# Seven-product groups on eight cores: which products share a PSUM bank, and which engine does the additions

### What is the reference?

```python
xn = layernorm(x)                                   # x: 4 x 4096 x 1024, f32
q, k, v = split(xn @ Wqkv + bqkv)                   # rows of q and k divided by their norms
attn = (q * sum(k * v, axis=tokens)) @ Wout + bout
h = silu(xn @ w1.T * s1) * (xn @ w2.T * s2)         # 1024 -> 4096, weights are -1, 0, 1
h = gelu(h @ h1.T * sh1)                            # 4096 -> 4096
h = gelu(h @ h2.T * sh2)                            # 4096 -> 4096
return x + attn + h @ w3.T * s3                     # 4096 -> 1024
```

### What does the change do?

Products 1, 6, 7 and 4 of a group accumulate in one bank (two banks in turn), product 2 has a bank of its own, and 5 and 3 keep a pair. ScalarE copies the running sum out after product 1 (to `ta`), after 6 (to `tb`) and after 7 (to `tu`). Three additions on VectorE are left: products 2, 5 and 3, each onto one of the copies. Quarter 21 is read from PSUM. In a block's first group product 6 stands where product 2 stood, directly behind `thirds`, and product 2 behind product 5.

```diff
         def bank(k, G):
-            n = {1: 0, 2: 0, 6: 1, 7: 1, 4: 1}.get(k, 2 + G % 2)
+            n = {2: 2, 5: 3 + G % 2, 3: 3 + G % 2}.get(k, G % 2)
             return ps[:, n * 512:(n + 1) * 512]
...
             def group(G):                      # TensorE
...
-                else:
-                    if where(G - 1)[1] < 2:
-                        pe.wait_ge(s_g[11], result_count(G - 1))
+                elif g > 1:
+                    if where(G - 2)[1] < 2:
+                        pe.wait_ge(s_g[21], result_count(G - 2))
...
                 product(1, G, w, True)
                 if g > 0:
                     finish(G - 1)
                 else:
                     fourths(t, 15)
                     thirds(t, 15)
                     pe.wait_ge(s_a, G + 1)
-                    product(2, G, landed(pe, ("A12", t, g)), False)
+                    pe.wait_ge(s_S[2], G + 1)
+                    product(6, G, w, False)
                     pe.wait_ge(s_sil[21], unit_count(t, 15))
                     pe.wait_ge(s_h[21], unit_count(t, 15))
                 pe.wait_ge(s_S[1], G + 1)
                 if g > 1:
                     pe.wait_ge(s_c12, G - 1)
                 product(5, G, slot(RING.at[("S1", t, g)]), True)
-                pe.wait_ge(s_S[2], G + 1)
                 if g > 0:
-                    pe.wait_ge(s_c21, G)
-                product(6, G, w, True)
-                if g > 0:
+                    pe.wait_ge(s_S[2], G + 1)
                     pe.wait_ge(s_a, G + 1)
-                    product(2, G, landed(pe, ("A12", t, g)), False)
-                pe.wait_ge(s_b, G + 1)
+                    product(6, G, w, False)
+                    pe.wait_ge(s_c11, G)
+                product(2, G, landed(pe, ("A12", t, g)), True)
+                pe.wait_ge(s_k2, G + 1)
                 pe.wait_ge(s_S[3], G + 1)
                 product(7, G, slot(RING.at[("A21", t, g)]), False)
...
+            def copy_chain(dst, k, q, G, signal):          # ScalarE
...
+                ac.wait_ge(s_P[k], G + 1)
...
+                ac.activation(dst, bank(k, G), AF.Identity).then_inc(signal, 1)
...
                 if g > 0:
-                    rest(G - 1)
...
+                    results(G - 1, 22, tu[:, :], (s_c22, G))
+                    copy_chain(ta[:, :], 1, 11, G, s_a)
+                    results(G - 1, 21, bank(4, G - 1), (s_P[4], G))
                     results(G - 1, 12, tb[:, :], (s_c12, G))
-                results(G, 11, bank(1, G), (s_P[2], G + 1))
+                copy_chain(tb[:, :], 6, 12, G, s_k2)
+                results(G, 11, ta[:, :], (s_c11, G + 1))
+                copy_chain(tu[:, :], 7, 22, G, s_u3)
...
             def rest_22(G):                    # VectorE
-                ve.wait_ge(s_P[7], G + 1)
...
-                ve.tensor_tensor(tu[:, :], bank(7, G), ta[:, :], ALU.add).then_inc(s_u3, 1)
+                ve.wait_ge(s_P[5], G + 1)
                 ve.wait_ge(s_u3, G + 1)
                 ve.tensor_tensor(tu[:, :], bank(5, G), tu[:, :], ALU.add).then_inc(s_c22, 1)
...
             def rest_21_12(G):
-                ve.wait_ge(s_P[4], G + 1)
-                ve.tensor_tensor(ta[:, :], bank(4, G), ta[:, :], ALU.add).then_inc(s_c21, 1)
...
             def group(G):
...
-                ve.wait_ge(s_P[6], G + 1)
-                ve.wait_ge(s_a, G + 1)
...
-                ve.tensor_tensor(tb[:, :], bank(6, G), ta[:, :], ALU.add).then_inc(s_b, 1)
...
                 ve.tensor_tensor(a12, a12, a11, ALU.subtract).then_inc(s_S[4], 1)
...
+                ve.wait_ge(s_a, G + 1)
+                ve.tensor_tensor(ta[:, :], bank(2, G), ta[:, :], ALU.add).then_inc(s_c11, 1)
```

More of the change, by code:

```diff
@@ L285, in build_program @@
         s_T = {n: sem(f"s_T{n}") for n in range(1, 5)}
-        s_b, s_u3, s_c22, s_c21, s_c12 = sem("s_b"), sem("s_u3"), sem("s_c22"), sem("s_c21"), sem("s_c12")
+        s_k2, s_u3, s_c22, s_c11, s_c12 = sem("s_k2"), sem("s_u3"), sem("s_c22"), sem("s_c11"), sem("s_c12")
         s_y = {q: sem(f"s_y{q}") for q in (11, 12, 21, 22)}
@@ L655, in firsts @@
                         if u == 0:
-                            pe.wait_ge(s_y[11], y_count(last))
-                            pe.wait_ge(s_c21, last + 1)
-                        else:
-                            pe.wait_ge(s_c12, last + 1)
+                            pe.wait_ge(s_y[21], y_count(last))
+                        else:
+                            pe.wait_ge(s_c11, last + 1)
+                            pe.wait_ge(s_c12, last)
                     unit_product(w, 1, t, u)
@@ L665, in seconds @@
                     room(("second", 0, 0))
+                if t == 1 and u == 0:
+                    pe.wait_ge(s_c12, group_of(0, 2, 3) + 1)
                 if t == 0 and WO_TILES[u]:
@@ L786, in group @@
                     pe.wait_ge(s_h[21], unit_count(t, 14))
-                else:
-                    if where(G - 1)[1] < 2:
-                        pe.wait_ge(s_g[11], result_count(G - 1))
+                elif g > 1:
+                    if where(G - 2)[1] < 2:
+                        pe.wait_ge(s_g[21], result_count(G - 2))
                     else:
-                        pe.wait_ge(s_y[11], y_count(G - 1))
+                        pe.wait_ge(s_y[21], y_count(G - 2))
                 w = landed(pe, ("A11", t, g))
@@ L963, in gate @@
                 if t == 1:
-                    ac.wait_ge(s_y[21], 4)
+                    ac.wait_ge(s_y[11], 4)
                     ac.wait_ge(s_y[12], 4)
@@ L999, in results @@
                               scale=cst[:, col:col + 1]).then_inc(s_g[q], 1)
-            def rest(G):
-                results(G, 22, tu[:, :], (s_c22, G + 1))
-                results(G, 21, ta[:, :], (s_c21, G + 1))
+            def copy_chain(dst, k, q, G, signal):
+                t, g = divmod(G, NG)
+                ac.wait_ge(s_P[k], G + 1)
+                if g == 0:
+                    ac.wait_ge(s_sil[q], unit_count(t, 15))
+                elif where(G - 1)[1] < 2:
+                    ac.wait_ge(s_g[q], result_count(G - 1))
+                else:
+                    ac.wait_ge(s_y[q], y_count(G - 1))
+                ac.activation(dst, bank(k, G), AF.Identity).then_inc(signal, 1)
             def group(G):
-                t, layer, j = where(G)
-                g = G % NG
+                t, g = divmod(G, NG)
                 if g > 0:
-                    rest(G - 1)
[L1011 to L1017, removed]
-                    results(G - 1, 12, tb[:, :], (s_c12, G))
-                results(G, 11, bank(1, G), (s_P[2], G + 1))
+                    results(G - 1, 22, tu[:, :], (s_c22, G))
+                    copy_chain(ta[:, :], 1, 11, G, s_a)
+                    results(G - 1, 21, bank(4, G - 1), (s_P[4], G))
+                    results(G - 1, 12, tb[:, :], (s_c12, G))
+                copy_chain(tb[:, :], 6, 12, G, s_k2)
+                results(G, 11, ta[:, :], (s_c11, G + 1))
+                copy_chain(tu[:, :], 7, 22, G, s_u3)
+                if g == NG - 1:
+                    results(G, 22, tu[:, :], (s_c22, G + 1))
+                    results(G, 21, bank(4, G), (s_P[4], G + 1))
             for i in range(3):
@@ L1324, in rest_21_12 @@
             def rest_21_12(G):
-                ve.wait_ge(s_P[4], G + 1)
-                ve.tensor_tensor(ta[:, :], bank(4, G), ta[:, :], ALU.add).then_inc(s_c21, 1)
-                output(G, 21, ta[:, :], (s_c21, G + 1))
+                output(G, 21, bank(4, G), (s_P[4], G + 1))
                 ve.wait_ge(s_P[3], G + 1)
+                ve.wait_ge(s_k2, G + 1)
                 ve.tensor_tensor(tb[:, :], bank(3, G), tb[:, :], ALU.add).then_inc(s_c12, 1)
@@ L1388, in group @@
                 ve.tensor_tensor(a12, a12, a11, ALU.subtract).then_inc(s_S[4], 1)
-                output(G, 11, bank(1, G), (s_P[2], G + 1))
+                ve.wait_ge(s_a, G + 1)
+                ve.tensor_tensor(ta[:, :], bank(2, G), ta[:, :], ALU.add).then_inc(s_c11, 1)
+                output(G, 11, ta[:, :], (s_c11, G + 1))
                 if j == 0:
```

### What did one profiled run look like?

One profiled execution on the slowest core, in us unless ns is written; L12 is line 12 of the kernel. 1 busy time (PEld: TensorE's weight loads), 2 busy tenths in 40 slices (PEclk: granted clock), 3 DMA queues, 4 the chain that ended last, 5 costly groups with the idle time before them and its releaser, 6 DMA issues.

```text
span 2532.9 us, 33923 instructions; the slowest of 8 cores (2505.8 to 2532.9 us)
## 1 busy us (share of the span) xinstructions
PE 2482.9 (98%) x12015; PEld 1140.6 (45%) x12020; DVE 1211.0 (48%) x1538; ACT 555.0 (22%) x801; POOL 198.0 (8%) x378
## 2 busy tenths in 40 slices
PE   6899999999999999999999999999999999999999
PEld 4545444444444444444444444444444444444444
DVE  4733565676333335333335577763333453333354
ACT  4751133342111111111110055521111111111100
POOL 0000000000000000000000000000000000000000
PEclk9999988999999999999999999999999999999999
DMA  7732366865555545555458944455545555455475
GB/s 186 199 61 51 59 100 124 139 113 92 92 84 86 94 79 91 88 87 92 79 88 158 170 88 84 84 99 85 95 81 92 87 85 95 77 91 92 84 147 112
DMA packets 72881, 252.48 MB, mean 100 GB/s; under 512 B 8080, under 2 KB 8336, under 8 KB 72464
## 3 DMA queue, kind: packets, MB, share of 16 engines
q0 software_dynamic: 53712, 195.59, 46.9%
q1 hardware_dynamic: 19008, 54.72, 8.7%
HBM read 426.96 MB, written 18.87 MB: 176 GB/s over the span
## 4 chain that ended last, share of the span: by engine, by line
PE 93%; DVE 2%; issue 2%; DMA 1%; ACT 1%; DVEq 0%; POOL 0%; ACTq 0%; SPq 0%; POOLq 0%
PE ps L768 67%; PE ps L641 15%; PE ps L579 3%; PE ps L750 2%; PE ps L556 2%; PE ps L542 1%; PE ps L599 1%; DVE blk L1174 1%; DMA blk<-wkt 1%; DMA blk<-x_tm 1%; ACT blk L863 1%; PE ps L523 0%; PE ps L497 0%; PE ps L621 0%; DVE tb L1329 0%
## 5 line engine op out<-in xcount | busy, mean ns | idle before, releaser
L768 PE MATMUL ps<-blk,ring 128*128 128x512 f16 x8064 | 1742.6, 379 | 8.0 <-DVE tu L1319 3.2
L768 PEld LDWEIGHTS ps<-blk,ring 128*128 128x128 f16 x8064 | 787.8, 98 | 962.1 <-issue 12.2
L641 PE MATMUL ps<-blk,ring 128*128 128x512 f16 x1792 | 411.9, 394 | 3.0 <-DVE tu L1224 2.9
L641 PEld LDWEIGHTS ps<-blk,ring 128*128 128x128 f16 x1792 | 179.8, 100 | 231.7 <-issue 74.0
L388 POOL DMA_DIRECT2D ring<-h_t x256 | 135.2, 528 | 1402.7 <-PE ps L768 1247.3
L1378 DVE TENSOR_TENSOR tb<-ps,ta 128x512 f32<-128x512 f32 x72 | 49.8, 691 | 400.9 <-PE ps L768 400.5
L1388 DVE TENSOR_TENSOR ring<-ring 128x2048 f16<-128x2048 f16 x72 | 88.2, 1225 | 177.0 <-PE ps L768 177.0
L998 ACT ACTIVATE blk<-ps,cst 128x512 f16<-128x512 f32 x64 | 44.0, 687 | 549.9 <-PE ps L768 549.9
L1329 DVE TENSOR_TENSOR tb<-ps,tb 128x512 f32<-128x512 f32 x72 | 49.8, 691 | 188.8 <-PE ps L768 188.6
L998 ACT ACTIVATE blk<-ta,cst 128x512 f16<-128x512 f32 x64 | 46.2, 722 | 336.3 <-DVE ta L1326 336.3
L1174 DVE TENSOR_TENSOR blk<-blk 128x2048 f16<-128x2048 f16 x96 | 113.4, 1219 | 4.8 <-ACT blk L998 3.7
(11 more groups left out here) (102 smaller groups left out, 1314.1 us busy)
## 6 DMA issues: line engine op xcount, KB each, us to landing
ring<-h_t POOLq DMA_DIRECT2D x256, 512.0 KB, 6.2
ring<-w_t POOLq DMA_DIRECT2D x96, 512.0 KB, 10.0
blk<-x_tm SPq DMA_DIRECT2D x32, 512.0 KB, 6.5
blk<-x_fm SPq DMA_DIRECT2D x16, 512.0 KB, 8.8
part_fm<-blk SPq DMA_DIRECT2D x16, 512.0 KB, 5.4
blk<-part_fm SPq DMA_DIRECT2D x32, 256.0 KB, 20.9
out_fm<-blk SPq DMA_DIRECT2D x32, 256.0 KB, 8.3
ring<-wqkv_t POOLq DMA_DIRECT2D x8, 512.0 KB, 14.9
```

The source lines that it names most:

```text
L641: m = pe.matmul(out, left, right, start=(k in (1, 2, 5) and c == 0), stop=(c == 3), skip_group_check=k not in (1, 2, 5))
L768: m = pe.matmul(bank(k, G), w[:, kc * 128:(kc + 1) * 128], chunk(OPERAND[layer][k], kc), start=(first and kc == 0), stop=(kc == 15), skip_ ...
```

### How fast was the old version?

| | |
|---|---|
| median of 3 runs | 2535.07 us |
| profiled execution: its own time / span of its slowest core | 2534.4 / 2532.9 us |
| TensorE busy | 2482.9 us (98% of the span) |
| VectorE busy | 1211.0 us (48%) |
| ScalarE busy | 555.0 us (22%) |
| GpSimd busy | 198.0 us (8%) |
| chain of waits that ended last, TensorE's share | 93% |
| of it line 768, the products of the groups | 67% |

### Did it help?

Run time went up by 0.77%.

The changed kernel takes 2547.79 us against 2534.45 us, medians of 18 runs each, which is 13.3 us or 0.5% more. The ratio on record is 1.0077, 95% interval 1.0039 to 1.0115; it is not the ratio of these medians (1.0053). The executions of either kernel lie mostly on two levels some 24 us apart, 6 of 18 on the lower one before and 2 of 18 after, so that this ratio overstates the change: on the upper level the medians are 2534.6 and 2546.5 us, on the lower 2509.0 and 2522.9. The two profiled executions are alike and differ by 11.8 us (2534.4 and 2546.19, spans 2532.9 and 2544.4 us).

What follows compares the result with a forecast made beforehand. The prediction took the groups to be bound by TensorE, with only 8.0 us of waits in them. It summed 2535.1 + 12.3 - 2.8 = 2544.6 us and predicted 2544.5 us, range 2527 to 2556.

Steps and rivals of the forecast that it cites:

- The wait: First group of each block: product 6 waits some 6.2 us for the second weight sum, 12.3 us together.
- The steady groups: Groups after a block's first: additions off the path, copies of about 0.60 us hidden, the same 24.2 us per group.
- The rival that a copy comes late in every group: Every group: ScalarE's copy late, 0.75 us in each of 72 groups, 54 us, about 2600 us; slower by over 2%, chance 0.04.
- What is given back: First group of each block: product 7 no longer waits for the addition of line 1378, 2.8 us less in both.
- The end of a block: No term of its own; after product 7's copy the next product 1 was said to stand between, lasting 3.5 us.
- 2535.1 + 12.3 - 2.8: Whole kernel: 2535.1 us plus product 6's waits less product 7's former waits gives 2544.6 us, 0.4% more.
- the 9.5 of the forecast: First groups of both blocks, net: 12.3 us of waits for product 6 less 2.8 us given back at product 7.

### Why was the prediction right, and the term that it lacked?

The main cause of the measured loss is the new place of product 6 in the first group of each block. It stands directly behind the gate's last matmuls and needs a weight sum that VectorE makes only behind the gate's last additions, so TensorE stands idle for 6.24 us twice (12.5 us), and then runs at half its clock for a few microseconds (3.8 us more busy time). Two runs show it from both sides: with product 2 alone put back in that place the changed kernel took 2532.88 us, 0.9993 of the kernel before (interval 0.9980 to 1.0007), and that one wait alone, put into the kernel before, took it from 2534.45 to 2550.41 us (one execution).

- *The wait.* The prediction took it from the trace of the kernel before: when TensorE went on there, and when the sum ended. It forecast 12.3 us; 12.5 were measured. That step was right.
- *The steady groups.* The prediction held that the additions taken from VectorE are off the path and that the copies on ScalarE stay hidden behind another product. The trace agrees: 1,388 matmuls in 300 us before and after, with VectorE's work there down from 117.25 to 101.49 us and ScalarE's up from 42.65 to 57.73 us. And with the order restored, all the rest of the change is worth -1.6 us, and its interval includes no change at all. The rival that a copy comes late in every group did not come about.
- *What is given back.* The prediction took 2.8 us off, since product 7 no longer waits for an addition that is gone. The size was right, the reason for the most part wrong, so that this term came out by luck. In the first group of a block product 7 used to follow product 6 directly, with the addition between them; now products 5 and 2 stand between them. With product 2 put back and the addition still gone, 2.2 us of wait on ScalarE's copy came in its place.
- *The end of a block* was left out of the sum. The prediction held that another product always stands between a copy and the product that runs on in its bank, but there product 4 follows product 7 directly. Product 4 waited for an addition three times, 3.2 us together, in the last groups of the blocks; now it waits twice for a copy, 1.8 us, which is 1.4 us to the good.
- *The term that was missing* is the clock. The sum "2535.1 + 12.3 - 2.8" let TensorE come out of a 6 us wait at full speed. In the trace after, the granted clock in the 3 us behind either wait is 0.50 (1.2 GHz) where it was 1.00 (2.4 GHz), and the matmuls of the groups are busy for 1746.4 us instead of 1742.6. The Trainium skill, in "TensorE: Matmul & The Clock Gate", section "What's actually happening", says that TensorE's clock is at half its rate after idling and that work releases it. The trace agrees, with 0.50 behind a wait of 6.24 us and 1.00 again some 3 to 5 us on (core 3). With the same wait filled by matmuls that nobody reads, the clock stayed at 1.00 and the kernel took 2543.69 us, about 2.5 us less than the 2546.19 us of the changed kernel's profiled execution.

The terms as measured are 12.5 + 3.8 - 2.8 - 1.4 and 0.3 of a wait that grew (2.0 to 2.3), 12.4 us, beside the 9.5 of the forecast. The medians differ by 13.3 us and the profiled executions by 11.8, so the direction and the wait held, and the size was 2 to 4 us short.

### What carries over to other kernels?

Where one engine is busy 98% of the time and hardly waits for the others, work taken from them can buy little: here 104 us less on VectorE, with the order of the products kept, changed the time by 1.6 us, which is within its interval. Look instead at what a new order makes that engine wait for, above all in the first round of a loop, where the producers are still busy with the stage before. At a seam between two stages, keep a product there that needs nothing which the stage before still has to make, and put a product between one that another engine must read and the next into the same bank. When a wait like these, of some 6 us on TensorE, goes into a sum, add the time that the matmuls behind it lose at half the clock; here two waits lost 3.2 to 5.6 us beyond their own length.

### What did the runs show of the hardware that was not expected?

A wait of about 6.3 us cost more than itself: 1.35 us more in block 0 and 2.24 us in block 1 for the same 48 matmuls (11.87 and 12.76 us instead of 10.52) when the wait alone was put into the kernel before. How long the clock stayed at 0.50 differs from core to core: in the changed kernel some 3 and 5 us on core 3, and some 6 and 3 us on core 7, for block 0 and block 1. Waits of up to 1.6 us in the same groups left the granted clock at 1.00, as in this stretch of the kernel before behind its wait of 1.58 us:

```profile
597.00:600.00 3.00, 2.38 (x12) 1.11 (x13) 3.00 (x4) 0.00 (x0) 0.00 (x0) 1.00 1.00 182
```

Copying a running sum out of a PSUM bank between two products that accumulate in it took ScalarE 597 ns, as its one copy did before, and the matmuls that ran on in that bank showed no cost: 1742.4 us busy with the order restored, and 1742.6 before.
